# Last expert layer: a deeper software pipeline for the 128-row blocks, with four PSUM banks for the up product and one each for rows and results

### Which function is being tuned?

```python
# h: the tokens after seven layers before this one; last attention layer, then the last expert layer
h = h + _L3_attn_ref(_layernorm(h, axis=-1), ...)
h = h + _L3_ffn_ref(_layernorm(h, axis=-1), L3_ffn_Wr, L3_ffn_sWg, L3_ffn_sWu, L3_ffn_sWd, L3_ffn_Wg, L3_ffn_Wu, L3_ffn_Wd)

def _swiglu_ffn(x, wg, wu, wd):
    return jax.nn.silu(x @ wg) * (x @ wu) @ wd

def _L3_ffn_ref(hidden_states, Wr, sWg, sWu, sWd, Wg, Wu, Wd):   # E = 64 experts, K = 6, NS = 2, D = F = 128
    x = hidden_states.reshape(-1, d)
    shared = jnp.zeros_like(x)
    for e in range(NS):
        shared = shared + _swiglu_ffn(x, sWg[e], sWu[e], sWd[e])
    probs = jax.nn.softmax(x @ Wr, axis=-1)
    top_w, top_i = jax.lax.top_k(probs, K)
    top_w = top_w / jnp.sum(top_w, axis=-1, keepdims=True)
    gate = jnp.zeros((N, E), dtype=x.dtype).at[jnp.arange(N)[:, None], top_i].set(top_w)
    routed = jnp.zeros_like(x)
    for e in range(E):
        routed = routed + _swiglu_ffn(x, Wg[e], Wu[e], Wd[e]) * gate[:, e:e + 1]
    out = (shared + routed + x).reshape(B, S, d)
```

### What does the change do?

Hidden is turned two steps behind the up product instead of one, and the down product comes three steps behind instead of two. The eight PSUM banks, two for each of four tiles, are dealt anew: four for the up products, two for turned hidden, one for turned rows, one for results. Hidden gets a third buffer. ScalarE's copy of turned hidden moves back a step with it, and VectorE copies the result ahead of `mix` instead of behind it. The sync queue and the rings of 6 are as before.

```diff
--- before.py
+++ after.py
@@ -1890,13 +1890,15 @@
     NB, RING, GATHERS, AHEAD = BLOCKS_3, 6, 2 * len(room), 8
     HALF_TILES = TILES // 2
     ALL = 2 * NB
+    UPS = 4
+    TURN, DOWN = 2, 3
     with ExitStack() as ctx:
         sb, ps, sem = allocators(nc, ctx, "f3b")
         x, xt, y = sb("x", [P, RING, C]), sb("xt", [P, 2, P]), sb("y", [P, RING, C])
-        first, hidden, ht = sb("first", [P, 2, F]), sb("hidden", [P, 2, F]), sb("ht", [P, 2, F])
+        first, hidden, ht = sb("first", [P, 2, F]), sb("hidden", [P, 3, F]), sb("ht", [P, 2, F])
         rows_y = [t[:, :, :].rearrange("p t e -> p (t e)")[:, K * C * j:K * C * (j + 1)].rearrange("p (k c) -> p k c", k=K)
                   for t in room for j in range(2)]
-        side, up, turned, back = (ps(n, [P, 2, 512]) for n in ("side", "up", "turned", "back"))
+        side, up, turned, back = ps("side", [P, 512]), ps("up", [P, UPS, 512]), ps("turned", [P, 2, 512]), ps("back", [P, 512])
         x_loaded, y_stored = ([sem(f"{n}{u}") for u in range(RING)] for n in ("x_loaded", "y_stored"))
         gathered = [sem(f"gathered{u}") for u in range(GATHERS)]
         x_turned, xt_ready, up_ready, first_ready, hidden_ready, h_turned, ht_ready, y_ready, y_copied = (
@@ -1956,9 +1958,9 @@
         def _(pe):
             def turn_x(b):
                 pe.wait_ge(x_loaded[b % RING], 16 * (b // RING + 1))
-                if b >= 2:
-                    pe.wait_ge(xt_ready, b - 1)
-                pe.transpose(side[:, b % 2, 0:P], x[:, b % RING, :], R.c("ident")).then_inc(x_turned, 1)
+                if b >= 1:
+                    pe.wait_ge(xt_ready, b)
+                pe.transpose(side[:, 0:P], x[:, b % RING, :], R.c("ident")).then_inc(x_turned, 1)
 
             chosen = {}
 
@@ -1970,11 +1972,11 @@
 
             def go_up(b):
                 pe.wait_ge(xt_ready, b + 1)
-                if b >= 2:
-                    pe.wait_ge(hidden_ready, b - 1)
+                if b >= UPS:
+                    pe.wait_ge(hidden_ready, b - UPS + 1)
                 load_group(b)
                 e = chosen[b]
-                pe.matmul(up[:, b % 2, 0:2 * F], xt[:, b % 2, :],
+                pe.matmul(up[:, b % UPS, 0:2 * F], xt[:, b % 2, :],
                           w_up[:, :, :, :].rearrange("p e k f -> p (e k f)")[:, bass.ds(e * (2 * F), 2 * F)],
                           start=True, stop=True).then_inc(up_ready, 1)
 
@@ -1982,42 +1984,43 @@
                 pe.wait_ge(hidden_ready, b + 1)
                 if b >= 2:
                     pe.wait_ge(ht_ready, b - 1)
-                pe.transpose(turned[:, b % 2, 0:P], hidden[:, b % 2, :], R.c("ident")).then_inc(h_turned, 1)
+                pe.transpose(turned[:, b % 2, 0:P], hidden[:, b % 3, :], R.c("ident")).then_inc(h_turned, 1)
 
             def go_down(b):
                 pe.wait_ge(ht_ready, b + 1)
-                if b >= 2:
-                    pe.wait_ge(y_copied, b - 1)
+                if b >= 1:
+                    pe.wait_ge(y_copied, b)
                 e = chosen.pop(b)
-                pe.matmul(back[:, b % 2, 0:C], ht[:, b % 2, :],
+                pe.matmul(back[:, 0:C], ht[:, b % 2, :],
                           w_down[:, :, :].rearrange("p e c -> p (e c)")[:, bass.ds(e * C, C)],
                           start=True, stop=True).then_inc(y_ready, 1)
 
             pe.wait_ge(weights_loaded, 16 * 12)
             turn_x(0)
-            for b in range(ALL + 2):
+            for b in range(ALL + DOWN):
                 if b + 1 < ALL:
                     turn_x(b + 1)
                 if b < ALL:
                     go_up(b)
-                if 0 <= b - 1 < ALL:
-                    turn_h(b - 1)
-                if 0 <= b - 2 < ALL:
-                    go_down(b - 2)
+                if 0 <= b - TURN < ALL:
+                    turn_h(b - TURN)
+                if 0 <= b - DOWN < ALL:
+                    go_down(b - DOWN)
 
         @block.scalar
         def _(act):
-            for b in range(ALL + 1):
+            for b in range(ALL + TURN):
                 if b < ALL:
                     act.wait_ge(up_ready, b + 1)
                     if b >= 2:
                         act.wait_ge(hidden_ready, b - 1)
-                    act.activation(first[:, b % 2, :], up[:, b % 2, 0:F], ACT.Silu).then_inc(first_ready, 1)
-                if b >= 1:
-                    act.wait_ge(h_turned, b)
-                    if b >= 3:
-                        act.wait_ge(y_ready, b - 2)
-                    act.copy(ht[:, (b - 1) % 2, :], turned[:, (b - 1) % 2, 0:P]).then_inc(ht_ready, 1)
+                    act.activation(first[:, b % 2, :], up[:, b % UPS, 0:F], ACT.Silu).then_inc(first_ready, 1)
+                c = b - TURN
+                if c >= 0:
+                    act.wait_ge(h_turned, c + 1)
+                    if c >= 2:
+                        act.wait_ge(y_ready, c - 1)
+                    act.copy(ht[:, c % 2, :], turned[:, c % 2, 0:P]).then_inc(ht_ready, 1)
 
         @block.vector
         def _(dve):
@@ -2027,20 +2030,20 @@
                 dve.wait_ge(x_turned, b + 1)
                 if b >= 2:
                     dve.wait_ge(up_ready, b - 1)
-                dve.tensor_copy(xt[:, b % 2, :], side[:, b % 2, 0:P]).then_inc(xt_ready, 1)
+                dve.tensor_copy(xt[:, b % 2, :], side[:, 0:P]).then_inc(xt_ready, 1)
 
             def mix(b):
                 dve.wait_ge(first_ready, b + 1)
-                if b >= 2:
-                    dve.wait_ge(h_turned, b - 1)
-                dve.tensor_tensor(hidden[:, b % 2, :], up[:, b % 2, F:2 * F], first[:, b % 2, :], ALU.mult).then_inc(
+                if b >= 3:
+                    dve.wait_ge(h_turned, b - 2)
+                dve.tensor_tensor(hidden[:, b % 3, :], up[:, b % UPS, F:2 * F], first[:, b % 2, :], ALU.mult).then_inc(
                     hidden_ready, 1)
 
             def copy_y(b):
                 dve.wait_ge(y_ready, b + 1)
                 if b >= RING:
                     dve.wait_ge(y_stored[b % RING], 16 * (b // RING))
-                dve.tensor_copy(y[:, b % RING, :], back[:, b % 2, 0:C]).then_inc(y_copied, 1)
+                dve.tensor_copy(y[:, b % RING, :], back[:, 0:C]).then_inc(y_copied, 1)
 
             def combine(t):
                 dve.wait_ge(gathered[t % GATHERS], 16 * K * (t // GATHERS + 1))
@@ -2053,13 +2056,13 @@
 
             copy_x(0)
             done = 0
-            for b in range(ALL + 2):
+            for b in range(ALL + DOWN):
                 if b + 1 < ALL:
                     copy_x(b + 1)
+                if 0 <= b - DOWN < ALL:
+                    copy_y(b - DOWN)
                 if b < ALL:
                     mix(b)
-                if 0 <= b - 2 < ALL:
-                    copy_y(b - 2)
                 if b >= NB + 20 and (b - NB) % 9 == 8 and done < HALF_TILES:
                     combine(done)
                     done += 1
```

### What did one profiled run look like?

The page is one execution under the profiler, slowest core; times in us unless marked ns, Lnnn a source line. Parts: engine busy times, 40 slices in busy tenths (PEclk is TensorE's granted clock), DMA queues, the critical chain, the costliest instruction groups (busy, mean ns, idle before and its releaser), DMA issues. The chain is left out here.

```text
span 3754.9 us, 36742 instructions
## 1 busy us (share of the span) xinstructions
PE 2069.3 (55%) x8953; PEld 1306.1 (35%) x8953; DVE 2065.8 (55%) x5611; ACT 836.5 (22%) x2002; POOL 649.7 (17%) x773
## 2 busy tenths in 40 slices
PE   3446999839543477883327632232232484378770
PEld 3423444416322254531314322222222242156660
DVE  7942333233377243334223499999999715545662
ACT  1132222215111222231104211111111252123320
POOL 0001111020314100001340100000000000771607
PEclk9985555569655688786758766666666696789985
DMA  5415332221001755203231250000000011144432
GB/s 213 185 43 89 55 60 39 59 71 40 18 20 30 119 86 81 50 21 102 82 48 51 74 218 0 0 0 0 0 0 1 0 34 49 47 138 120 138 98 61
DMA packets 282670, 238.54 MB, mean 64 GB/s; under 512 B 67499, under 2 KB 259144, under 8 KB 280190
## 3 DMA queue, kind: packets, MB, share of 16 engines
q1 hardware_dynamic: 266110, 207.74, 21.8%
q0 software_dynamic: 13824, 26.43, 2.7%
q10 hardware_dynamic: 2560, 2.37, 0.5%
HBM read 146.78 MB, written 83.23 MB: 61 GB/s over the span
## 5 line engine op out<-in xcount | busy, mean ns | idle before, releaser
L1132 DVE TENSOR_REDUCE a_peak<-a_pS 96x2 f32<-96x384 f32 x256 | 132.1, 551 | 321.4 <-PE a_pS L962 168.2
L1005 PE MATMUL a_pO<-a_prob,a_vrow 96*32 96x192 f32 x1024 | 294.8, 443 | 1.8
L1081 ACT ACTIVATE a_prob<-a_pT 96x384 f32<-96x384 f32 x256 | 123.8, 484 | 459.1 <-PE a_pT L994 459.1
L1977 PE MATMUL f3b_up<-f_w_up,f3b_xt 128*128 x540 | 183.9, 424 | 37.8 <-DVE f3b_xt L2030 28.0
L994 PE MATMUL a_pT<-a_qt,a_kt 19*96 19x192 bf16 (+1 forms) x512 | 163.9, 338 | 0.0
L1005 PEld LDWEIGHTS a_pO<-a_prob,a_vrow 96*32 96x32 f32 x1024 | 114.8, 138 | 106.4 <-issue 24.2
L3531 POOL TENSOR_TENSOR hT<-f_y,hT 128x128 f32 (+1 forms) x24 | 10.9, 454 | 814.4 <-ACT f_y L3656 814.4
L2036 DVE TENSOR_TENSOR f3b_hidden<-f3b_up,f3b_first 128x128 f32<-128x128 f32 x270 | 78.7, 291 | 122.6 <-ACT f3b_first L2015 120.9
L3683 DVE MATCH_REPLACE8 f_sel_proc<-f_top,f_sel_proc 128x256 f32<-128x256 f32 x360 | 144.4, 408 | 0.0
L2015 ACT ACTIVATE f3b_first<-f3b_up 128x128 f32<-128x128 f32 x270 | 75.0, 278 | 305.9 <-PE f3b_up L1977 302.8
L1160 DVE COPY a_o<-a_pO 64x192 f32<-64x192 f32 x128 | 44.5, 348 | 176.6 <-PE a_pO L1005 175.3
(11 more groups left out here) (580 smaller groups left out, 5554.1 us busy)
## 6 DMA issues: line engine op xcount, KB each, us to landing
tok_xin<-in_x_dram SPq DMA_DIRECT2D x16, 2048.0 KB
f_xs<-zeros SPq DMA_DIRECT2D x43, 512.0 KB, 4.7
f3b_x<-f_xs SPq DMA_DIRECT2D x270, 64.0 KB
f_ys<-f3b_y SPq DMA_DIRECT2D x270, 64.0 KB
parts<-a_split SPq DMA_DIRECT2D x32, 288.0 KB
a_final<-scratch SPq DMA_DIRECT2D x80, 96.0 KB, 2.0
a_qA<-parts SPq DMA_DIRECT2D x64, 96.0 KB, 3.9
scratch<-a_o SPq DMA_DIRECT2D x128, 48.0 KB, 1.9
```

The costliest lines, as they stand in the source:

```text
L1005: last = pe.matmul(to, vrow[:, n % 2, half, h, :], prob[:, h % 2, half, :], start=(half == 0), stop=(half == 1))
L1081: act.activation(prob[:, h % 2, :, :], pT[:, h % 2, 0:2 * T].rearrange("p (a t) -> p a t", a=2), ACT.Exp, scale=scale).then_inc(exp_done, 1)
L1132: dve.tensor_reduce(peak[:, n % 2, :, h], pS[:, h % 2, 0:2 * T].rearrange("p (a t) -> p a t", a=2), AX, ALU.max).then_inc(max_done, 1)
L1977: pe.matmul(up[:, b % 2, 0:2 * F], xt[:, b % 2, :], w_up[:, :, :, :].rearrange("p e k f -> p (e k f)")[:, bass.ds(e * (2 * F), 2 * F)], st ...
```

### What were the times without the change?

| what | value |
|---|---|
| median of three runs | 3765.08 us (3757.62 to 3765.31) |
| profiled execution | 3756.76 us |
| its span in the profile | 3754.9 us |
| first and last turning of rows in `blocks_3` (270 of them) | 3299.8 us, 3651.8 us |
| granted TensorE clock, 3320 to 3420 us and 3420 to 3520 us | 1.00 and 0.98 |
| TensorE busy in the same two stretches | 88.13 us and 84.28 us of 100 |
| chain that ended last, share of the span | f3b_up product 3%, loads of f3b_x 2%, f3b_back product 1%, issue 1% |

### What happened to the run time?

Change in run time: +1.7%.

| what | before | after |
|---|---|---|
| median | 3765.19 us (4 runs) | 3826.11 us (4 runs, 3825.37 to 3841.19) |
| ratio after / before, 95% interval | | 1.0173 (1.0142 to 1.0203) |
| profiled execution, its span | 3756.76 us, 3754.9 us | 3825.81 us, 3824.0 us |
| first and last turning of rows in `blocks_3` | 3299.8 us, 3651.8 us: 352.0 us | 3306.3 us, 3719.0 us: 412.7 us |
| one block of 270 | 1.30 us | 1.53 us |

The kernel became slower by 61 us, and the stage of the change by 60.7 us. The stage begins 6.5 us later in the profiled execution after.

The account below looks back on a forecast made before the run. Late row loads were taken to bound the last stage at 1.40 us a block against 1.30, 270 x 0.10 = +27 us; long transfers weighing more than short ones made it +36 us: 3801 us, range 3762 to 3850.

Parts of the forecast that it names:

- the order on the sync queue: Last stage: a load waits for an earlier block's result copy, so it is issued three steps ahead instead of four.
- the loop of three steps: Last stage, load to turning: 1.75 us plus a transfer of about 2.45 us, 1.40 us a block against 1.30.
- The transfer: Loads of row blocks: about 2.45 us each, from 2.19 to 3.06 us on the chain.
- The time to the load's issue: From a step's begin on the sync queue: four steps of 1.05 less 2.30 leave 1.9 us, 1.75 us now.
- The way out that the prediction named: Typical row transfer under 2.0 us: loads hold to 1.25 us a block, about 3750 us; faster had chance 0.16.
- the new order on VectorE: Last stage: putting the result's copy ahead of the product gives some 0.15 us back.
- The wait for hidden: TensorE in the last stage: turning two steps behind takes away 18.2 us, but this is hidden behind the transfers.
- Single banks for rows and results cost nothing: PSUM banks in the last stage: no cost in either case, as each is emptied a step before its next use.

### Why was the prediction right in direction and short in size?

The stage's length, first to last turning of rows, in us. The banks of before are two for each tile; those of the change are four for the up product, two for turned hidden and one each for rows and results. In the last row each store stands four slots later on the sync queue, so that a load waits only for a free place in the ring of six. Each length is from one profiled execution, and the kernel before alone took 3743.7 to 3763.0 us in 18 executions on one chip, so a difference of a few us between two lengths doesn't say much by itself.

| lead of a load over its turning | kernel before | changed kernel | changed depth and order, banks of before |
|---|---|---|---|
| three steps | 417.4 | 412.7 (the change) | not run |
| four steps | 352.0 (the kernel before) | 362.1 | not run |
| bounded by the ring alone (stores four slots later) | 322.5 | 352.4 | 313.2 |

**The main cause is the order on the sync queue.** The load of block n stands there behind the store of block n-7, so it can't be issued before that block's result is copied. The change moved the down product and with it this copy one step back, and with them the load: three steps ahead of its use instead of four. With nothing but that lead shortened, the kernel before took 3825.8 us, 1.0196 times its time on the same chip, and its stage 417.4 instead of 352.0 us; with nothing but the lead given back, by putting each store one slot later, the changed kernel took 3767.18 us (1.0036), its stage 362.1 us instead of 412.7. The prediction named this mechanism and its forecast of a slower kernel came in, 3826.11 us against 3801 us, within the range of 3762 to 3850.

**The step that was short is the loop of three steps.** The prediction took 1.75 us from a step's begin (its turning of rows) to the load's issue plus a transfer of 2.45 us, 1.40 us a block, and with some weight for long transfers +36 us; measured was 1.53 us a block and +61 us.

- The transfer was sized well: the chain through the stage after has 56 pieces of such loads, 1.73 to 4.73 us, mean 2.44 us. It had been put between two loads of the kernel before, 2.19 and 3.06 us, while that kernel's chain has 22 of 1.82 to 3.77 us. The way out that the prediction named, a typical transfer under 2.0 us, didn't come: the median of the 56 is 2.2 us. The Trainium skill's page "DMA: Bandwidth & Descriptors", section "Anatomy of one DMA", has a fit of 2.0 us plus the bytes at 436 GB/s for the path through GpSimd. For 64 KB that is an estimate of 2.15 us; these loads go over the sync queue, and that median is near it, the long ones are not.
- The time to the load's issue was too short. It was worked out as four steps of 1.05 us less the 2.30 us from one load's issue to its turning, and 0.15 us less for the new order on VectorE. But those 2.30 us had been read across a step of 1.25 us, which a late row block had stretched (turnings in the kernel before: start, duration, engine, line):

```profile
3401.28 0.27 PE L1961 MATMUL f3b_side<-cst,f3b_x 128*128 128x128 f32 x1
...
3402.53 0.33 PE L1961 MATMUL f3b_side<-cst,f3b_x 128*128 128x128 f32 x1
```

  So too much was taken off, by 0.20 us. Counted in the timelines over blocks 12 to 259, the time from a step's begin to the load's issue had a median of 2.12 us in the kernel before, 2.12 us with only its lead shortened, and 1.95 us in the changed kernel; the gain from the new order is there with 0.17 us. The mean in the changed kernel was 2.18 us, as about a quarter of the steps took more than 2.3 us, and the prediction had no term for these. With 2.44 us from issue to turning in the mean, three steps took 4.62 us, which is 1.54 us a block, and nothing of the loss is left over.

**The wait for hidden did go, as was said, and it bought little.** Turning hidden two steps behind the up product was to take away 18.2 us of waits, and after the change no such wait is left ahead of that turning. At three steps of lead the changed kernel's stage is only 4.7 us shorter than that of the kernel before (412.7 against 417.4), since TensorE waits for rows instead. With the banks of before and loads that wait only for the ring, depth and order together are worth 9.3 us (313.2 against 322.5), and of the whole kernel 0.9901 against 0.9939 of the time before.

**"Single banks for rows and results cost nothing" was wrong.** The argument was that each is emptied a step before its next use; that leaves out the time of the round trip. Down product, copy and next down product over one bank take 0.52 + 0.29 + 0.25 = 1.06 us, while the step with two banks runs at 0.87 to 1.02 us. The single bank for rows closes a second loop, of 2.13 us over two steps, since VectorE copies the rows behind the result's copy and the product. With loads that wait only for the ring, the changed kernel's stage took 352.4 us; with two banks for rows 340.8, with two for results 348.8, with two for both and two for the up product 313.2 us. Two loops of nearly the same length stood beside each other, and taking away one showed little. In the change itself this cost lies mostly behind the late loads: 10.1 us show at four steps of lead (362.1 against 352.0; the whole kernel took 1.0036 times the time before, 1.0022 to 1.0049), none at three. The page "PSUM — Partial Sum Buffer" of the Trainium skill, section "PSUM bank collisions raise a hardware error", has software guard PSUM by bank and quadrant of 32 partitions, or simply by bank, and not by address; by that rule the free columns of the one bank are no way around the copy, which takes all 128 partitions. No run here tried it otherwise.

**The clock doesn't explain the loss.** TensorE was granted 1.00 and 0.98 of its full speed in the same two stretches of 100 us before and after, and behind 3520 us rather more after the change (0.95) than before it (0.91, then 0.87).

Left open: what made some loads take over 3 us. The transfers on the chain were longer before (22 pieces, mean 2.93 us) than after (56, mean 2.44 us), but where loads have more slack the chain meets only the latest ones, so that doesn't measure the queue.

### What carries over to other kernels?

When a pipeline is made deeper, follow every queue that issues in order: a store moved back takes the loads behind it along, and a lead counted in ring places (six here) can be three steps in truth. Here one edit of that order, stores four slots later with nothing else touched, made the kernel before 0.6% faster, and with the deeper pipeline on double banks 1.0%. In this kernel a single PSUM bank for results cost time because product, copy and the signal back took 1.06 us together and the step with two banks only 0.87 to 1.02; add up that round trip before you take a bank away. And where giving back one suspected buffer changes little, a second loop of the same length may stand behind it, so try both together.

### What was not expected of the hardware?

- The way back from VectorE's copy to TensorE's next product into the same bank took 0.25 us from the copy's end to the weight load (copy from 3404.83 for 0.29 us, weight load at 3405.37), nearly as long as the copy itself. From VectorE's copy of rows to the next turning it was 0.18 us; what sets either was not taken apart.
- A wait of TensorE of some 0.24 us for such a copy is booked as issue and not as a wait for VectorE: 55.0 us in 222 such waits with rows on two banks and results on one, and 3.0 us in 14 with both on two. "Issue" ahead of a product is not always free of a cause in the program.
